# Graph network on one core: the V2 projection as plain fp32 in four 32-column tiles

**Profiler page.** The page is one execution under the profiler, slowest core; times in us unless marked ns, Lnnn a source line. Parts: engine busy times, 40 slices in busy tenths (PEclk is TensorE's granted clock), DMA queues, the critical chain, the costliest instruction groups (busy, mean ns, idle before and its releaser), DMA issues.

```text
span 189.0 us, 4538 instructions
## 1 busy us (share of the span) xinstructions
PE 176.7 (93%) x1930; PEld 135.4 (72%) x1930; DVE 124.7 (66%) x182; ACT 90.8 (48%) x139; POOL 8.5 (5%) x28
## 2 busy tenths in 40 slices
PE   7887999999999995997999799999999999999983
PEld 3677978999999993775776286667776765875761
DVE  5425321232471079998799879999799985995731
ACT  3333500001000085579798299683499743791521
POOL 7820000000000000000000000000000000000000
PEclk9999999999999999999999999999999999999999
DMA  5999999999988995998549906899949999100002
GB/s 143 343 297 346 419 421 423 404 397 381 371 312 331 343 345 212 336 420 355 201 139 418 350 14 234 336 352 418 355 151 402 374 425 427 78 0 0 5 0 83
DMA packets 8606, 53.69 MB, mean 284 GB/s; under 512 B 1126, under 2 KB 1126, under 8 KB 2828
## 3 DMA queue, kind: packets, MB, share of 16 engines
q1 hardware_dynamic: 8588, 53.42, 74.4%
HBM read 53.03 MB, written 0.39 MB: 283 GB/s over the span
## 4 chain that ended last, share of the span: by engine, by line
PE 64%; DVE 16%; DMA 8%; ACT 6%; SPq 4%; issue 1%
PE bank L742 30%; PE bank L810 19%; DVE w_lo L428 10%; DMA raw<-in_weights 8%; PE bank L845 4%; ACT late L367 3%; SPq L217 2%; PE bank L1026 2%; PE bank L1009 2%; PE bank L719 1%; ACT w_hi L310 1%; DVE turned L460 1%; PE bank L792 1%; PE bank L834 1%; PE bank L968 1%
## 5 line engine op out<-in xcount | busy, mean ns | idle before, releaser
L428 DVE TENSOR_TENSOR w_lo<-raw,w_hi 128x1024 fp32r<-128x1024 f32 x60 | 69.5, 1218 | 4.6 <-ACT w_hi L310 4.5
L310 ACT ACTIVATE w_hi<-raw 128x1024 fp32r<-128x1024 f32 x60 | 58.9, 1051 | 27.7 <-DMA raw<-in_weights 27.7
L810 PE MATMUL bank<-turned,raw 128*64 128x96 f32 x1280 | 56.6, 247 | 1.9 <-DMA raw<-in_weights 1.9
L810 PEld LDWEIGHTS bank<-turned,raw 128*64 128x64 f32 x1280 | 53.4, 137 | 4.8 <-issue 3.1
L742 PE MATMUL bank<-w_hi,a_hi 128*96 128x512 f32 x112 | 36.9, 397 | 0.0
L742 PE MATMUL bank<-w_lo,a_hi 128*96 128x512 f32 x112 | 36.4, 393 | 0.0
L742 PE MATMUL bank<-w_hi,a_lo 128*96 128x512 f32 x112 | 35.3, 393 | 0.0
L742 PEld LDWEIGHTS bank<-w_hi,a_lo 128*96 128x96 f32 x112 | 18.1, 161 | 7.8
L742 PEld LDWEIGHTS bank<-w_lo,a_hi 128*96 128x96 f32 x112 | 18.1, 161 | 7.7
L742 PEld LDWEIGHTS bank<-w_hi,a_hi 128*96 128x96 f32 x112 | 17.5, 161 | 7.1 <-issue 0.2
L335 ACT ACTIVATE a_hi<-turned 128x384 fp32r<-128x384 f32 x2 | 1.0, 523 | 25.3 <-DVE turned L460 25.2
(11 more groups left out here) (155 smaller groups left out, 127.5 us busy)
## 6 DMA issues: line engine op xcount, KB each, us to landing
raw<-in_weights SPq DMA_DIRECT2D x45, 1024.0 KB, 6.8
raw<-in_weights SPq DMA_DIRECT2D x10, 512.0 KB, 9.6
x<-in_x SPq DMA_DIRECT2D x2, 192.0 KB, 2.6
out_x<-x SPq DMA_DIRECT2D x2, 192.0 KB, 2.1
ev<-in_biases SPq DMA_DIRECT2D x3, 48.0 KB
packed_i<-in_packed SPq DMA_DIRECT2D x1, 41.5 KB, 8.3
late<-in_edge_rows SPq DMA_DIRECT2D x1, 13.0 KB
```

The source lines that it names most:

```text
L310: a.activation(w_hi[:, s % RING, :], raw[:, u % RAW, c, :], ACT.Copy).then_inc(hi_ready, 1)
L428: v.tensor_tensor(w_lo[:, s % RING, :], raw[:, u % RAW, c, :], w_hi[:, s % RING, :].bitcast(f32), ALU.subtract).then_inc(raw_used[u % RAW], 1)
L810: ins = t.matmul(psum[b][lo:lo + P // 2, n % HC * N:(n % HC + 1) * N], raw[:, u % RAW, c, col:col + P // 2], tile[:, k, :], start=False, s ...
```

**Old kernel.**

| what | value |
|---|---|
| median of 3 runs | 192.5 us |
| the profiled execution's own time | 190.82 us |
| its span | 189.0 us |
| TensorE (PE) busy | 176.7 us, 93% |
| VectorE (DVE) busy | 124.7 us, 66% |
| ScalarE (ACT) busy | 90.8 us, 48% |
| chain that ended last, by engine | PE 64%, DVE 16%, DMA 8%, ACT 6% |
| DMA | 53.69 MB, mean 284 GB/s |
| granted TensorE clock | full in all 40 slices |

**Computes.**

```python
h = relu(layernorm(x))                       # x: 96 x 1024
# block 1: attention over a graph mask (16 heads of 64)
q, k, v = h @ wq.T + bq, h @ wk.T + bk, h @ wv.T + bv
q2, k2, v2 = q @ wiq.T + biq, k @ wik.T + bik, v @ wiv.T + biv
scores = einsum('hnd,hmd->hnm', q2, k2) / 8 + mask
out = einsum('hnm,hmd->hnd', softmax(scores), v2)
x = x + out @ wo.T + bo
# block 2: two SAGE layers;  block 3: one GCN layer;  block 4: two GCN layers
# each: h = relu(layernorm(x)); products with weights, and aggregations A @ h with 96 x 96 matrices
```

**Change tried.** V2 leaves the split path: its eight chunks are read in the raw slots as plain fp32. The 96 activation columns are stationary in three tiles of 32 columns, which write PSUM rows 0 to 95 of output columns 0 to 767; a fourth tile of 32 columns writes rows 96 to 127 and holds the last 256 output columns of the three groups side by side. VectorE brings those back to their rows and adds their bias, which a new 32 x 256 load carries. V2's splits of weights and activations go. VectorE moves Q2 ahead of the counts and K2 as soon as TensorE has it, with no split between. ScalarE's splits of O's chunks move behind the exponentials. An aggregation's matmul over 128 columns becomes two over 64, and an opening's two matmuls read 64 rows each.

```diff
-WHOLE = [*range(BEFORE[Q], BEFORE[V2])]
+WHOLE = [*range(BEFORE[Q], BEFORE[O])]
@@ sync
                         sp.dma_start(b_raw[p:p + 12, :], biases).then_inc(biases_loaded, 16)
+                    sp.dma_start(side_bias[N:P, :], side).then_inc(side_loaded, 16)
@@ scalar
-            wide_hi("vT", 0, vT)
-            weights_hi(BEFORE[V2] + 8)
             for p in range(4):
...
-                weights_hi(BEFORE[O] + (0, 1, 1, 2)[p])
             for p in (0, 2):
-                if p == 2:
-                    weights_hi(BEFORE[O] + 3)
                 b = wait_full((f"probsT{p // 2}", p % 2))
                 a.activation(PT[:, 4 * p:4 * p + 4, :], tview(b, N), ACT.Copy).then_inc(drained[b], 1)
-            copy_out(V2, (0,))
+                weights_hi(BEFORE[O] + 1 + p // 2)
+            b = wait_full((V2, 0))
+            a.activation(ev[:, V2 % 2, hcols(0)], psum[b][0:N, :], ACT.Copy).then_inc(v2_kept, 1)
@@ vector
             step(v.tensor_scalar(kind_i[:, 1, :], kind_i[:, 0, :], KINDS - 1, None, ALU.bitwise_and))
+            biased_out("q2T", Q2, q2T)
...
-            weights_lo(BEFORE[V2] + 2)
...
-            weights_lo(BEFORE[V2] + 4)
-            biased_out("q2T", Q2, q2T)
-            weights_lo(BEFORE[V2] + 6)
             biased_out("k2T", K2, k2T)
-            weights_lo(BEFORE[V2] + 8)
...
-            weights_lo(BEFORE[O] + 1)
             normalized(2)
             normalized(3)
             for p in (1, 3):
-                if p == 3:
-                    weights_lo(BEFORE[O] + 2)
+                weights_lo(BEFORE[O] + (p + 1) // 2)
                 b = wait_full((f"probsT{p // 2}", p % 2))
                 v.tensor_copy(PT[:, 4 * p:4 * p + 4, :], tview(b, N)).then_inc(drained[b], 1)
-            copy_out(V2, 1)
+            b = wait_full((V2, 1))
+            v.tensor_copy(ev[:, V2 % 2, HB:MAIN], psum[b][0:N, 0:MAIN - HB])
+            dve.wait_ge(side_loaded, 16)
+            def side_out(b, q, r):
+                return v.tensor_tensor(ev[r * RG:(r + 1) * RG, V2 % 2, MAIN:D],
+                                       psum[b][N:P, q * SIDE:(q + 1) * SIDE], side_bias[N:P, :], ALU.add)
+            side_out(b, 0, 2).then_inc(drained[b], 1)
+            b, _ = FILL[V2, 0]
+            dve.wait_ge(v2_kept, 1)
+            side_out(b, 0, 0)
+            side_out(b, 1, 1).then_inc(drained[b], 1)
@@ tensor: open_whole
-                    settle(t.matmul(psum[b][:, 0:HC * N], warm[:, 0:P], warm[:, 0:HC * N], start=True, stop=False))
+                    rows = slice(j * P // 2, (j + 1) * P // 2)
+                    settle(t.matmul(psum[b][:, 0:HC * N], warm[rows, 0:P], warm[rows, 0:HC * N], start=True, stop=False))
@@ tensor: new
+            def tiled(i, name, tile, begin=0, end=KC):
+                banks = [FILL[i, j][0] for j in range(2)]
+                def block(k, j):
+                    u, c = divmod(BEFORE[i] + k, 2)
+                    w = raw[:, u % RAW, c, :]
+                    left, right = ((0, HB), (HB, MAIN))[j]
+                    for r in range(NG):
+                        rows = slice(r * RG, (r + 1) * RG)
+                        t.matmul(psum[banks[j]][rows, 0:right - left], tile[:, k, rows], w[:, left:right],
+                                 start=False, stop=k == KC - 1)
+                    for q, r in enumerate(((0, 1), (2,))[j]):
+                        ins = t.matmul(psum[banks[j]][N:P, q * SIDE:(q + 1) * SIDE],
+                                       tile[:, k, r * RG:(r + 1) * RG], w[:, MAIN:D],
+                                       start=k == 0 and q == 0, stop=k == KC - 1 and (j == 1 or q == 1))
+                    return ins
+                for k in range(begin, end):
+                    u, c = divmod(BEFORE[i] + k, 2)
+                    if k % HC == 0:
+                        wait_drained((name, k // HC))
+                    if u < RAW:
+                        pe.wait_ge((first_loaded, raw_loaded)[c][u], 16)
+                    elif c == 0:
+                        pe.wait_ge(raw_loaded[u % RAW], 16 * (u // RAW + 1))
+                    for j in range(2):
+                        ins = block(k, j)
+                        if k == KC - 1:
+                            ins.then_inc(full[banks[j]], 1)
+                        elif j == 1:
+                            ins.then_inc(raw_used[u % RAW], 1)
+                if end == KC:
+                    owed[0] = raw_used[u % RAW]
@@ tensor: aggregate
-                        ins = t.matmul(psum[b][:, c * N:(c + 1) * N], tile[:, kk * P:(kk + 1) * P], AT, start=True,
-                                       stop=True)
+                        for lo in (0, P // 2):
+                            col = kk * P + lo
+                            ins = t.matmul(psum[b][lo:lo + P // 2, c * N:(c + 1) * N], tile[:, col:col + P // 2], AT,
+                                           start=True, stop=True)
@@ tensor: V2
-            product(V2, 0, "vT", end=2, last=False)
+            tiled(V2, "vT", vT, 0, 2)
...
-            product(V2, 0, "vT", begin=2, end=6, last=False)
+            tiled(V2, "vT", vT, 2, 6)
             for p in range(4):
                 if p == 2:
-                    product(V2, 0, "vT", begin=6, end=7, last=False)
+                    tiled(V2, "vT", vT, 6, 7)
...
-            product(V2, 0, "vT", begin=7, tail=1)
+            tiled(V2, "vT", vT, 7)
             bias(O)
             for e in range(2):
-                wait_drained((V2, e))
+                if e == 0:
+                    pe.wait_ge(v2_kept, 1)
+                else:
+                    for j in range(2):
+                        wait_drained((V2, j))
```

More of the change, by code:

```diff
@@ L13 @@
 HC = KC // 2
+RG = 32
+NG = N // RG
+MAIN = 768
+SIDE = D - MAIN
 TW = HC * N
@@ L67 @@
 KEYED = [(0, 5), (5, 9), (9, 13)]
-ACT_HI = ["vT", "headsT", "mean1T", "h1T", "hiddenT", "mean2T", "h2T", "h3T", "gT"]
+ACT_HI = ["headsT", "mean1T", "h1T", "hiddenT", "mean2T", "h2T", "h3T", "gT"]
 HI_COUNT = {}
@@ L72, with gnn_kernel @@
         HI_COUNT[_name, _j] = len(HI_COUNT) + 1
-FROM_SBUF = {("vT", 0): 1, ("vT", 1): 2}
 PACKED = 3 * EC + 5 * KC + 4
-def gnn_kernel(nc, x_in, weights, biases, packed, edge_rows, out):
+def gnn_kernel(nc, x_in, weights, biases, packed, edge_rows, side, out):
     f32, f32r, bf16, i32 = mybir.dt.float32, mybir.dt.float32r, mybir.dt.bfloat16, mybir.dt.int32
@@ L115, in gnn_kernel @@
         rs = sb("rs", [BR, N], f32r)
+        side_bias = sb("side_bias", [P, SIDE])
         warm = sb("warm", [P, HB], bf16)
@@ L173, in gnn_kernel @@
         drained = [sem(f"drained{b}") for b in range(8)]
-        wide_lo = sem("wide_lo")
         act_hi = sem("act_hi")
@@ L193, in gnn_kernel @@
         x_kept = sem("x_kept")
+        side_loaded, v2_kept = sem("side_loaded"), sem("v2_kept")
         def tcols(j):
@@ L328, in acts_hi @@
                     a.activation(a_hi[:, slot, j * HC:j * HC + k, :], tview(b, k=k), ACT.Copy).then_inc(act_hi, 1)
[L330 to L335, removed]
             def norm(layer, i=None):
@@ L434, in wait_full @@
                 return b
-            def copy_out(i, j):
-                b = wait_full((i, j))
-                v.tensor_copy(ev[:, i % 2, hcols(j)], psum[b][0:N, :]).then_inc(drained[b], 1)
             def acts_lo(name, slot, halves=(0, 1), k=HC):
@@ L447, in acts_lo @@
                         .then_inc(drained[b], 1)
[L449 to L454, removed]
             def biased_out(name, i, tile):
@@ L551, in _ @@
             biased_out("vT", V, vT)
-            wide_low("vT", 0, vT)
             def last_keys(name, p):
@@ L817, in whole @@
                         owed[0] = raw_used[u % RAW]
+            def tiled(i, name, tile, begin=0, end=KC):
[29 more added lines that the diff above has]
+                    owed[0] = raw_used[u % RAW]
             def wait_low(key):
[L820 to L823, removed]
+                wait_drained(key)
             def wait_split(g):
@@ L1065 @@
         "packed": np.concatenate([edges, columns.view(np.int32), edge_w.view(np.int32)], axis=1),
-        "edge_rows": padded[0:2].copy(),
+        "edge_rows": padded[0:2].copy(), "side": biases[V2:V2 + 1, MAIN:].repeat(RG, axis=0),
     }
```

**Predicted.** The prediction took VectorE's order to set the end around the change. It summed 2.5 us (second half of the heads), 1.6 us (aggregations) and 0.4 us (openings) to 4.5 us, forecasting 188 us, range 185.5 to 197 us.

**Effect.** Run time went down by 1.2%.

The changed kernel takes 189.62 us (median of 20 runs, 188.26 to 192.33) against 191.56 us for the kernel before (20 runs): ratio 0.988, 95% interval 0.986 to 0.991, so 1.2% faster: 1.9 us by the medians, 2.2 us by the ratio. The profiled execution took 188.26 us, span 186.5 us; that of the kernel before took 190.82 us, span 189.0 us.

What follows compares the result with a forecast made beforehand.

Steps and rivals of the forecast that it cites:

- V2 takes 11 us if all four tiles stream at once: V2's product: 768 columns per tile and chunk, 1.38 us a chunk, 11 us in all with four tiles streaming.
- the second pass of one fp32 matmul holds back the next tile: Strongest counter-case, V2's product: 22 instead of 11 us, heads 6 us later, kernel about 197 us; no separate chance given.
- Exponentials at 77 us, 4 us earlier: Softmax start: without V2's splits K2 moves at about 73 us, so exponentials start at 77 instead of 81.3 us.
- Gives back nearly 2 us, the second half of the heads ends 2.5 us earlier: Behind the exponentials: O's first splits, probability copies and V2 moves return nearly 2 us; heads end some 2.5 us earlier.
- Aggregations 1.6 us, 0.4 us off each of four: Aggregations on the chain: two paired records at 43 ns each replace one at 123 ns, saving 1.6 us.
- Openings 0.4 us: The openings, changed to read 64 rows per matmul: perhaps 0.4 us gained.

Runs made afterwards that it cites:

- V2's part alone: Changed kernel with aggregations back to one matmul over 128 columns and openings back to 128 rows; 190.53 us, ratio 0.9926 to the kernel before.
- pairs and openings alone: Kernel before with only the aggregations in two 64-column matmuls and the openings on 64 rows each; 190.94 us, ratio 1.0004.
- side moves cut: Changed kernel with each of V2's three side moves cut from 256 to 16 columns; 189.23 us, ratio 0.984 to the kernel before.

**Why the prediction was right, and where it was too high.**

The direction was right and 189.62 us lies in the stated range, 185.5 to 197 us. The size was not: the sum was 4.5 us off the kernel before, and 1.9 us came (189.62 against 191.56 us), a little under half. "Faster by over 2%" had the best chance, 0.45; the 1.2% that came belongs to "within 2%", which had 0.27. That 188 us and 189.62 us lie so close is in part luck: the forecast started from 192.5 us, the median of 3 runs, and over 20 runs the kernel before takes 0.9 us less.

**The main cause.** The new V2 part shortens the wait for the softmax by 3.3 us, and 2.9 us of it is given back in the work that ScalarE and VectorE have behind the softmax. From K2's last matmul to the last exponential the trace goes from 15.93 to 12.60 us; from there to VectorE's row of nine low splits it goes from 5.84 to 8.76 us. Behind the exponentials ScalarE has O's first high split, and VectorE two low splits, two copies of probabilities, V2's copy and three side moves in one line, while it had been idle for 2.0 of the 5.84 us of the exponentials. With one of these splits put back between the exponentials, the exponentials took 0.96 us longer and the stage behind them 1.23 us less: most of that gain was only moved. So V2's part, forecast at 2.5 us, gave 0.3 us in the trace, and 0.6 to 2.3 us in timed runs with V2's part alone (ratio 0.9881 to 0.9971): less than forecast either way.

- "V2 takes 11 us if all four tiles stream at once": right. The first passes of all four start within 0.02 us, a chunk takes 1.31 us, eight about 10.5 us. What the prediction feared most, that the second pass of one fp32 matmul holds back the next tile and doubles V2's time, did not come.
- "Exponentials at 77 us, 4 us earlier": 77.59 us, 3.71 us earlier, but for other reasons in part. Of the 3.71 us, 1.35 us is K2 ending earlier, 0.69 us of it by shorter openings and 0.66 us by first weights that landed earlier in that execution. And a term was left out: the load of the exponential's table, 1.28 us. In the kernel before it ran at 77.11 us, while ScalarE waited for the first maximum anyway; in the changed kernel it waits for that maximum itself and stands ahead of the first exponential. Why it waits in one and not in the other was not tried. With the table loaded early the first exponential came 5.48 instead of 6.76 us after K2's end, and the row of nine splits 1.14 us earlier. The Trainium skill, "ScalarE: Activation LUTs", What ACT_TABLE_LOAD costs, gives about 1283 ns for the load, and the trace agrees; the drain of about 1380 ns that it adds is not seen, as the exponential starts 1.29 us after the load began.
- "Gives back nearly 2 us, the second half of the heads ends 2.5 us earlier": the step that failed, and the main error. The stage gives back 2.9 us. The heads end 2.14 us earlier by the clock of the trace (90.70 against 92.84 us), but only 0.79 us earlier counted from K2's end. Then ScalarE's next high split, 0.95 us, stands ahead of the row of nine, which the prediction did not count: the row starts 0.4 us earlier, counted from K2's end.
- "Aggregations 1.6 us, 0.4 us off each of four": the four fall from 7.33 to 5.95 us (1.38 us) and the last small one from 0.69 to 0.57 us. The working was off: the 48 records that it priced at 123 ns are those of three aggregations with 16 each, so its prices, 16 at 123 ns against 32 at 43 ns, give 0.6 us each. On the chain the records took 115 ns before (7.33 us for 64) and 46 ns after (5.95 us for 128). The rows just behind the aggregations grow, such as 22.20 to 22.36 us, so the stage from O's residual to the end gains 0.8 us: 84.84 us before, 84.01 us after, and 84.04 us with the pairs and openings alone in the kernel before. Why those rows grow was not tried.
- "Openings 0.4 us": too low, where TensorE does not pause. Four of them on the chain fall by 0.16 us each, and from the landing of the first weights to K2's end the trace goes from 53.86 to 53.17 us. Two more traces without a pause there agree: 53.18 us with one split put back and short openings, 54.09 us with V2's part alone and long ones. With pairs and openings alone, TensorE paused 1.42 us in that stretch and nothing was left.

The fallen clock is not what held the changed kernel up. There TensorE stands still for 2.1 us between the halves of the heads and then, while it works on, falls to the 1.2 GHz level for about 3.4 us. With zeros multiplied in that gap the clock stayed whole, the stages kept their length (8.77 against 8.76 us for the one in question), and the kernel took 190.69 us, ratio 0.993 (0.988 to 0.998): not faster than the changed kernel. In two other traces the clock fell as the second half of the heads ran, and that cost 0.3 us (V2's part alone) and 0.6 us (side moves cut).

**What stays open.** The traces and the timed runs do not divide the gain alike. By the traces the openings give 0.7, V2's part 0.3 and the stage of the aggregations 0.8 us, together 1.8 us, near the 1.9 us of the medians. Timed, V2's part alone gives 0.3 to 1.2%, more than its 0.3 us, and pairs and openings alone give nothing that shows (ratio 1.000, 0.995 to 1.006). TensorE pauses ahead of K2's end, for 0.4 to 1.4 us in all, in four of the six traces with short openings and in neither of the two with long ones; so the openings' gain may often turn into such a pause, which is not shown. One candidate for V2's part, only argued: in the kernel before, the chain ran through the landing of V2's first weights, a wait of 5.78 us for a transfer, so a slow transfer cost it more.

**What to carry to other kernels.**

When work is taken from an engine that works in order, ask what it does next and when its inputs come: VectorE lost 8.8 us here, and yet its row of nine splits behind the softmax started only 0.4 us earlier, counted from K2's end. Work that ran inside a wait, such as a table load, can stand behind the wait in the changed kernel; look for it in the old idle time before counting the gain. Read a gain by stages between fixed events, such as K2's end and the last exponential, because the first weights alone land up to 2 us apart in the traces of this case.

**What the runs showed of the hardware that was not expected.**

Four fp32 column tiles run at once although each matmul is two passes: three first passes start together, the fourth tile follows 0.02 us later, and the second passes start 0.45 us behind the first. After a pause of TensorE of 2.1 us the granted clock fell to 0.50 while the next work was already running. With V2's part alone the pause was 2.1 us too, and the clock fell as the heads' second half ran, which took 1.22 instead of 0.91 us. With the side moves cut the pause was 1.4 us, and the heads' second half took 1.51 us instead of 0.91 us, because the clock fell as it began and not behind it. In the run with one split put back the pause was 0.88 us and the clock stayed at 1.00.
